# Attention's gathers of expert rows: loop unrolled, constant waits, indices from the table, each waiting for the one before

### Which function is being tuned?

```python
# xn = layernorm(x); x is (4, 1024, 256)
out = x + attention(xn, w_qkv, w_proj) + experts(xn, router_w, ...)

# attention: 16 heads of 16, keys within 128 places of the query
attn = einsum('bhqd,bhkd->bhqk', q, k) / sqrt(16)
attn = where(abs(idx[None, :] - idx[:, None]) > 128, -1e9, attn)
o = einsum('bhqk,bhkd->bhqd', softmax(attn), v)

# experts: each token takes 8 of 64 routed experts and one shared one
top_scores, top_idx = top_k(sigmoid(xn @ router_w), 8)
routed = sum over the 8 of weight * (silu(xn @ gate_e) * (xn @ up_e)) @ down_e
shared = (silu(xn @ shared_gate) * (xn @ shared_up)) @ shared_down
```

### Which lines change?

The 32 index copies by ScalarE (`copy_slots`), the ring and its semaphore go. GpSimd's gathers, before a first round and a loop over the others, are written out for all 32 tiles, so that every wait is on a constant, and each takes its indices from the table `idx8`. The increments of `pool_tick` behind the waits go. Each gather signals its end on the engine through a new semaphore `described`, and each but the first waits for that signal of the one in front. The other waits keep their counts.

```diff
--- before.py
+++ after.py
@@ -1203,7 +1203,6 @@
     pT = sb("pT", [P, 2 * HG, 3 * P])
     oT = sb("oT", [P, T])
     rec = sb("rec", [P, 2, HT, HG])
-    idx_ring = sb("idx_ring", [P, 2, K], I32)
 
     S1, S2, OB = 0, 3, 6
     RING = 3
@@ -1214,8 +1213,7 @@
     hi_done, nmax_ready, rec_ready = sem("hi_done"), sem("nmax_ready"), sem("rec_ready")
     s2_ready, p_ready, pv_done, o_read = sem("s2_ready"), sem("p_ready"), sem("pv_done"), sem("o_read")
     dve_tick, pe_tick, mask_ready = sem("dve_tick"), sem("pe_tick"), sem("mask_ready")
-    idx_ready, pool_tick, y_in, y_summed, y_added = (
-        sem("idx_ready"), sem("pool_tick"), sems("y_in", 2), sem("y_summed"), sem("y_added"))
+    described, y_in, y_summed, y_added = sem("described_y"), sems("y_in", 2), sem("y_summed"), sem("y_added")
 
     def is_first(g):
         return isinstance(g, int) and g == 0
@@ -1477,12 +1475,6 @@
                 nc.scalar.activation(pT[:, (j % 2) * HG + hh, 0:(hi - lo) * P], key_bank(j, hh)[:, 0:(hi - lo) * P],
                                      ACT.Exp).then_inc(p_ready, 1)
 
-            def copy_slots(i, h):
-
-
-                reach(act, y_in[h], i * (16 * K))
-                nc.scalar.copy(idx_ring[:, h, :].unsqueeze(1), idx8[:, bass.ds(i * 2 + h, 1), :]).then_inc(idx_ready, 1)
-
             def copy_values(g, half):
                 for hh in range(HG):
                     last = nc.scalar.copy(va[:, hh, half * HT:(half + 1) * HT, 0:DK],
@@ -1511,11 +1503,7 @@
                                 copy_values(g + 1, 0)
                             if j == 6:
                                 copy_outputs(g, 0)
-                    if j in (2, 6) and not is_last(g):
-                        copy_slots(g + 1, j // 4)
-
-            for h in range(2):
-                copy_slots(0, h)
+
             copy_values(0, 0)
             copy_values(0, 1)
             one_by_one(act, group)
@@ -1633,31 +1621,28 @@
 
             PACE, EARLY = HG * TT // (2 * K), 2
 
-            def gather(i, h):
-                if not is_first(i):
-                    pool.wait_ge(y_added, i * 2 + (h - 1))
-                    pool.sem_inc(pool_tick, 1)
-                pool.wait_ge(idx_ready, i * 2 + (h + 1))
-                pool.sem_inc(pool_tick, 1)
+            def gather(n):
+
+                i, h = divmod(n, 2)
                 for k in range(K):
                     scores = (h - 1) * K * PACE + k * PACE - EARLY
-                    if k >= EARLY and not (is_first(i) and h == 0):
+                    if n * K + k > 0:
+                        pool.wait_ge(described, n * K + k)
+                    if k == 0 and n > 1:
+                        pool.wait_ge(y_added, n - 1)
+                    if k >= EARLY and n > 0:
                         pool.wait_ge(s2_ready, i * (HG * TT) + scores)
-                        pool.sem_inc(pool_tick, 1)
                     nc.gpsimd.indirect_dma_start(
                         out=yg[:, h, k, :], out_offset=None, in_=y_d,
-                        in_offset=bass.IndirectOffsetOnAxis(ap=idx_ring[:, h, k:k + 1], axis=0)).then_inc(y_in[h], 16)
+                        in_offset=bass.IndirectOffsetOnAxis(ap=idx8[:, n, k:k + 1], axis=0),
+                        engine_sem=described).then_inc(y_in[h], 16)
 
             nc.gpsimd.memset(va[:, :, :, DK + 1:32], 0.0).then_inc(va_const, 1)
             nc.gpsimd.memset(va[:, :, :, DK:DK + 1], 1.0).then_inc(va_const, 1)
             for r in range(YR):
                 pool.wait_ge(y_out[r], 16 * (NB_ROUTED // (2 * YR)))
-                pool.sem_inc(pool_tick, 1)
-            gather(0, 0)
-            gather(0, 1)
-            with pool.Fori(1, NTILE // 2) as i:
-                for h in range(2):
-                    gather(i, h)
+            for n in range(NTILE):
+                gather(n)
 
 
 def merge(nc, ctx, keep, onorm, out):
```

### What does the profiler show before the change?

How to read it: one execution, slowest core, us unless ns; L and a number is a source line. 1 busy time by engine, 2 the same in 40 slices (tenths; PEclk the granted TensorE clock), 3 DMA queues, 4 the chain that set the end, 5 groups by cost and what they waited for, 6 DMA issues and landing times. The chain is left out here.

```text
span 1170.0 us, 33994 instructions
## 1 busy us (share of the span) xinstructions
PE 1090.5 (93%) x8297; PEld 798.3 (68%) x8298; DVE 766.5 (66%) x2491; ACT 755.2 (65%) x1914; POOL 623.1 (53%) x658
## 2 busy tenths in 40 slices
PE   6999799599999999999999999899999999999999
PEld 3544356389999999999999999345554545555457
DVE  6877779734444444444444444899999998999933
ACT  2555367567777777777777777266666666666653
POOL 0444200176666666665666655466666666666620
PEclk9999899889999999999999999699999999999999
DMA  6888810188878888888887765356665565656413
GB/s 218 215 213 213 237 47 1 51 270 255 253 237 255 241 254 252 246 239 247 253 237 201 210 200 166 95 147 155 158 171 144 138 172 157 154 144 157 123 60 122
DMA packets 142996, 213.79 MB, mean 183 GB/s; under 512 B 19425, under 2 KB 115682, under 8 KB 142946
## 3 DMA queue, kind: packets, MB, share of 16 engines
q0 software_dynamic: 27648, 86.02, 27.4%
q1 hardware_dynamic: 70946, 84.42, 25.6%
q10 hardware_dynamic: 44352, 42.74, 10.5%
HBM read 142.59 MB, written 70.26 MB: 182 GB/s over the span
## 5 line engine op out<-in xcount | busy, mean ns | idle before, releaser
L1030 POOL DMA_INDIRECT xb<-token_rows,idx_ring_x x320 | 303.2, 948 | 179.8 <-issue 152.9
L1058 PE MATMUL psum<-xTe,wb_and_xT_all_or_onorm 128*128 128x128 f32 x2560 | 339.8, 276 | 0.0
L1157 DVE TENSOR_SCALAR ys<-psum,xb 128x256 f32<-128x256 f32 x320 | 154.9, 484 | 266.2 <-PE psum L1067 265.6
L1647 POOL DMA_INDIRECT yg<-expert_rows,idx_ring x256 | 254.8, 996 | 128.8 <-PE psum L1356 48.4
L1058 PEld LDWEIGHTS psum<-xTe,wb_and_xT_all_or_onorm 128*128 128x128 f32 x2560 | 312.9, 193 | 0.1
L1477 ACT ACTIVATE pT<-psum 128x384 f32<-128x384 f32 (+1 forms) x512 | 215.3, 467 | 143.0 <-PE psum L1356 135.6
L1542 DVE CUSTOM_DVE_ANT_0 masked<-psum,mask_q 128x384 f32<-128x384 f32 (+1 forms) x512 | 245.6, 519 | 18.1 <-PE psum L1363 15.5
L1107 ACT COPY wb_and_xT_all_or_onorm<-wb_and_xT_all_or_onorm 128x512 f32 x320 | 197.7, 619 | 18.1 <-SPq L995 4.8
L1363 PE MATMUL psum<-qk 96*128 96x384 bf16 (+1 forms) x512 | 166.4, 328 | 28.6 <-DVE nmax L1542 15.8
L1067 PE MATMUL psum<-wb_and_xT_all_or_onorm,aT 128*128 x640 | 191.1, 381 | 0.6 <-DVE ys L1157 0.6
L1093 ACT COPY xTe<-psum 128x256 f32<-128x256 f32 x320 | 118.9, 372 | 101.7 <-PE psum L1048 91.8
(11 more groups left out here) (134 smaller groups left out, 1114.4 us busy)
## 6 DMA issues: line engine op xcount, KB each, us to landing
expert_rows<-ys ACTq DMA_DIRECT2D x160, 256.0 KB
wb_and_xT_all_or_onorm<-in_w_exp SPq DMA_DIRECT2D x64, 384.0 KB, 4.5
qk<-q_stacks SPq DMA_DIRECT2D x32, 384.0 KB
q_stacks<-wb_and_xT_all_or_onorm SPq DMA_DIRECT2D x32, 192.0 KB, 2.7
qk<-k_parts SPq DMA_DIRECT2D x32, 192.0 KB
k_parts<-wb_and_xT_all_or_onorm SPq DMA_DIRECT2D x28, 192.0 KB, 3.0
token_rows<-rows SPq DMA_DIRECT2D x8, 640.0 KB, 4.4
xb<-token_rows,idx_ring_x POOLq DMA_INDIRECT x320, 3.9
```

The costliest lines, as they stand in the source:

```text
L1030: nc.gpsimd.indirect_dma_start(out=xb[:, r, :], out_offset=None, in_=rows_d, in_offset=bass.IndirectOffsetOnAxis(ap=idx_ring[:, q, r:r + 1 ...
L1058: last = nc.tensor.matmul(banks[GU + r % NB][:, part * P:(part + 1) * P], wgu[:, r % NW, h, part * I:(part + 1) * I], xT[:, r % NX, h, :], ...
L1157: nc.vector.tensor_scalar(ys[:, r // 2 % YR, r % 2, :], banks[Y + r % 2][:, 0:D], xb[:, r % XR, bass.ds(e + W_COL, 1)], None, ALU.mult).th ...
L1647: nc.gpsimd.indirect_dma_start(out=yg[:, h, k, :], out_offset=None, in_=y_d, in_offset=bass.IndirectOffsetOnAxis(ap=idx_ring[:, h, k:k + 1 ...
```

### How long did it take before?

| what | value |
| --- | --- |
| time, median of 3 runs (lowest to highest) | 1170.41 us (1169.91 to 1172.02) |
| profiled execution, its own time | 1171.9 us |
| its span in the trace | 1170.0 us |
| granted TensorE clock, mean, as a share of full speed | 0.981 |
| busy: TensorE, VectorE, ScalarE, GpSimd | 1090.5, 766.5, 755.2, 623.1 us |
| attention's gathers (L1647, GpSimd) | 256, 996 ns each, 254.8 us busy, 128.8 us idle before them |

### What was expected?

TensorE and VectorE were taken to set attention's pace until gaps of 0.65 us made GpSimd's round 15.64 + 16 x 0.65 = 26.0 us; some 15 rounds x 2.2 us = 33 us more gave 1204 us, range 1167 to 1244 us.

### What happened to the run time?

About level: a run takes 0.19% more time than it did.

| | before | after |
| --- | --- | --- |
| time, median (lowest to highest) | 1170.91 us (1169.42 to 1172.52) | 1173.04 us (1171.53 to 1176.13) |
| runs | 39 | 39 |
| ratio, 95% interval | | 1.0019 (1.0014 to 1.0024) |
| span of the profiled execution | 1170.0 us | 1172.2 us |
| busy: TensorE, VectorE, ScalarE, GpSimd | 1090.5, 766.5, 755.2, 623.1 us | 1090.9, 769.0, 752.5, 627.5 us |

The kernel is 0.19% slower, about 2.1 us. Both times come from one series of runs, which is why the time before isn't the median of the three runs above. One of the 39 runs of the kernel before, a slow one of 1566.73 us, is left out of its range and of the ratio. The second fence is the page's group of the gathers.

What follows compares the result with a forecast made beforehand.

Steps and rivals of the forecast that it cites:

- What bounds the kernel: In attention's sixteen rounds of 23.85 us, TensorE (busy 22.11 us) and VectorE (21.91 us) set the pace; GpSimd has 8.21 us idle.
- a gap of 0.51 us: Average room between two gathers in GpSimd's round of attention; a gap staying below it is absorbed. Before the change, 0.30 us needed.
- The gap of 0.65 us: Estimated gap between attention's gathers once each waits for the one in front; makes GpSimd's round 26.0 us, 2.2 us over 23.85.
- the 33 us: Cost over attention: some 15 rounds x 2.2 us, on the path because VectorE needs each half's gathers before summing.
- The 0.82 and 0.88 us: Delays before gathers that had to wait: 0.82 us after the score mask, 0.88 us after GpSimd's own index copy.
- Neither sets the end, so I give them nothing: Removing ScalarE's 32 index copies and GpSimd's loop with its waits against registers was given no gain.
- The other side: GpSimd's signals are cheap, gap below 0.51 us: 1170 us, or 1168 without ScalarE's copies; within 0.2% chance 0.26, faster 0.13.

### Why was the prediction wrong?

**The main cause of the outcome.** The kernel became 0.19% slower because the first gather of each tile now starts 0.78 us behind the VectorE sum that frees its buffer, where before it was 0.97 us. Once a round a small VectorE copy of score maxima into bf16 comes 1.42 us behind that sum. It now begins 0.64 us into a gather, before it was 0.45 us, and is held to the gather's end: it takes 0.31 us for 0.18 us. VectorE and TensorE are each busy some 22 of a round's 24 us, and the delay reaches the end: the copies cost 2.1 us more over attention, and attention's rounds grew by 2.05 us (345.31 to 347.36 us from VectorE's first reciprocal to its last). Three edits show it. Four semaphore increments ahead of each tile's first gather in the changed kernel, which put it 1.04 us behind the sum, brought the time back to 1170.71 us, 0.9999 of before. The copy written as a maximum, at the same place in the gather, took 0.18 us and the kernel 1170.66 us, 1.0004 of before. And the kernel before, with only the order of two waits swapped so that its gather starts 0.81 us behind the sum, had the same copy at 0.33 us on average and rounds 2.56 us longer; its time was 1174.60 us, 0.36% more, of which some 1.7 us, by the profiled execution, come from a lower TensorE clock behind attention.

**What bounds the kernel: right.** The prediction said that TensorE and VectorE set the pace and GpSimd has room up to a gap of 0.51 us between gathers. With four increments between the wait for the end of the gather in front and all but a tile's first gather, the gap became 1.04 us, a round 31.0 us and the kernel 1285.65 us, 9.8% slower, and VectorE waited 95.4 us for gathers. So too large a gap does land on the path, in the way that was forecast; the forecast's own sum would give 15.64 + 16 x 1.04 = 32.3 us for that round.

**The gap of 0.65 us: wrong, and with it the 33 us.** The prediction took a gap of 0.65 us, made of it a round of 26.0 us for GpSimd and of that 33 us in all (which gives 1203.4 us; it rounded up to 1204). This is the step that failed: "each gather waits for the end of the one in front, so that nothing of its issue can be prepared behind its predecessor". The gap was measured at 0.30 us, as before, and is 0.30 us with the wait taken out as well. The 0.82 and 0.88 us, from which the estimate was drawn, belong to gathers behind a separate wait in GpSimd's sequencer: in both places the gather started 0.77 us after that instruction. It is 0.74 us behind a bare wait in the changed kernel, and 0.77 to 0.79 us behind the last increment in the one with increments. The added wait is no such instruction. It is part of the gather, and a gather whose own wait is released starts 0.30 us behind the gather in front, or 0.27 us behind a sum (with the wait for the end removed, when the wait for the sum took its place on the gather). What would have told this ahead is the place of the wait, on the gather or ahead of it; the delays taken belong to the other form.

**"Neither sets the end, so I give them nothing": wrong in its effect.** The prediction said this of ScalarE's index copies and of GpSimd's loop with its waits. GpSimd's bookkeeping between the sum and the first gather (increments, an arithmetic instruction and the wait for the index copy) was not on the path. But it set when the gather starts, and so what it meets. Its removal is the 0.19 us of the shift: before, the sequencer passed the wait for the index copy 0.16 us behind the wait for the sum, and the gather started 0.77 us after that second wait; after, the gather starts 0.74 us behind the wait for the sum. By its size alone the removal gained nothing that shows (1170.66 us with the copy as a maximum, 1170.55 us before); by its phase it cost 2.1 us.

**The other side: close, but short.** The prediction's alternative was that cheap signals leave the time at 1170 us, or 1168 us without ScalarE's copies. The gap did stay at 0.30 us; the time was 2.1 us above before, for the held copy, and the removed copies gave back nothing that shows. The range of 1167 to 1244 us held the time of 1173.04 us because it took in this alternative. That the kernel came out slower, as forecast, was luck: the forecast's 33 us came from a gap that didn't arise, and the 2.1 us from a collision that it didn't name.

### What carries over to other kernels?

Before pricing an added wait, ask whether it rides on the instruction or stands ahead of it: here the same wait left a gap of 0.30 us in the first form, and 1.04 us where increments behind it kept it a separate instruction. When an engine off the path starts its work earlier or later, look at what VectorE does at that moment: here a small copy into bf16 that began in the later part of an indirect gather was held to its end, and a two-input operation that does the same work wasn't. Differences of 0.2% between kernels with the same work can be phases; group the operations by form in both traces and look for the one line whose mean moved.

### What did the hardware show beyond that?

- In these runs a bf16 copy of 12 or 20 elements that began up to 0.50 us into a gather of 0.94 us took 0.18 us. One that began at 0.54 to 0.71 us ended with the gather, at 0.95 us, and took 0.41 down to 0.24 us; only in attention's last round were two let go some 0.1 us earlier. Between 0.50 and 0.54 us no copy lay. Six that began 0.79 us or later took 0.18 us again and ended behind the gather. So what counts is where in the gather the copy begins: one that began at 0.50 us ran undisturbed to 0.69 us. Whether a held copy starts late or runs long the record doesn't show. One copy, in the kernel with increments behind the wait, began 0.03 us ahead of a gather and took 0.24 us; why stays open.
- The Trainium skill, SBUF — State Buffer, section "Who interferes with whom", says that a VectorE copy or cast that runs in a two-port mode and GpSimd lock each other out of a shared port pair, that `tensor_tensor` takes only the read side of the pair, and that the writing of DMA descriptors needs its write side; the last two it calls inferred. The traces agree with the direction: the copy is held, and the maximum, at the same 0.64 us into the gather, takes 0.18 us.
- The same page, section "SBUF: two separate sides", says that whichever of the two starts first gets the pair for the whole instruction, and the other blocks. On the gather's side the traces differ: a copy that begins 0.45 us into it isn't held at all. That the copy runs in such a mode, and that the later part of the gather is the writing of descriptors, no run here shows.
- An increment of a semaphore on GpSimd takes 17 ns in the record, but four in a row delayed a gather by 0.26 us, and they stand 78 ns apart.
